# One core, a decoder of two layers: softmax attention with two heads to a slot's rows, and logits 25 heads behind the scores

## The chip, the cores and the metric

The kernel runs on one core of a Trainium2 chip. The metric is the device time of one execution in microseconds. TensorE (PE) multiplies, VectorE (DVE), ScalarE (ACT) and GpSimd (POOL) work elementwise, and SyncE (SP) issues most of the transfers. Each engine takes its instructions in the order in which they are written; semaphores tie the engines to each other.

## The reference

The program is a decoder of two layers over four sequences of 256 tokens with 128 features (T = 1,024 tokens): a gated delta rule, a gated cross attention and a mixture of experts in the first layer; linear attention, softmax cross attention and a feed-forward network with ternary weights in the second. After each of the six parts stands a residual sum and a layer norm. The change is in the softmax cross attention:

```python
# query: the decoder's tokens; key and value: ctx_1024; NUM_HEADS = 16, HEAD_DIM = 8
q = heads(query @ Wq + bq)          # 4 sequences, 16 heads, 256 tokens, 8
k = heads(ctx @ Wk + bk)
v = heads(ctx @ Wv + bv)
p = softmax(q @ k.T / sqrt(HEAD_DIM))
out = merge(p @ v) @ Wo + bo
```

## The kernel before

All intermediate results stay in the on-chip memory. Names: P = 128, T = 1,024, S = 256 tokens, NB = 4 sequences, AH = 16 heads, AD = 8 values per head, HALVES = 2 halves of 128 tokens; `ps` is the accumulation memory with eight banks of 512 floats per partition; `work` and `arena` are two large areas of on-chip memory that all stages use in turn, and `w1` holds the experts' weights, which nothing reads behind the mixture of experts.

**Queries and keys in three bf16 parts.** A float is written as the sum of three bf16 numbers (parts 0, 1, 2, largest first). A product of two such numbers is taken as six products of parts, (0,0), (0,1), (0,2), (1,0), (1,1), (2,0): `PAIRS_Q` says which part of the queries, how often, and `PAIRS_K` which parts of the keys. A head has 8 values, so six pairs are 48 rows of contraction. In a slot of the kernel before, 96 of 128 rows are used for a head: rows 0 to 47 hold the pairs, and three rows from 96 on hold the parts of the negative maximum, against ones on the key side. `Qt` and `Kt` are the slots, each of 16 heads by 256 tokens; there are three of them (`NSLOT`), so the fourth sequence takes the first one's slot again. The other rows hold zeros on one side. Scores contract rows 0 to 95 (`NR`), logits all 128.

**Where the rows come from.** The projection puts all heads' values in one column per token. Spreading them over a slot's rows is done by transfers: three per sequence for the keys, out of `k_scr` in the device memory (`load_keys`), and six for the queries, within the on-chip memory (`load_queries`); SyncE issues all of them. VectorE splits the queries of sequence 0 into parts and GpSimd those of the others (`split_queries`). Slots are cleared beforehand by ScalarE (`act_slots`) and GpSimd (`pool_clear`).

**The order of work on TensorE** is one loop in `pe_softmax`. At step t it takes scores t + AHEAD, logits t, and, in two of four steps, half of a group of value matmuls (`mix`: four heads, each on 32 columns of the array). `AHEAD` was 22 and is the distance in heads between scores and logits. Scores serve only the maxima: VectorE reduces each bank of scores to its row maxima (`maxima`), three banks take turns (`SBANK`). After 16 of them TensorE turns the maxima (`turn_max`), VectorE splits them into three parts (`parts_of_max`), and three transfers write them into the slot's last rows (`load_max`). Logits come out less the maximum, so ScalarE takes the exponential straight out of the bank and writes `Pb`, which `mix` reads. Logits have two banks (`lbank`) and, once scores are over (`WIDE`), four. `to_tokens` turns results back, VectorE divides by the sum (`normalise`), ScalarE takes banks out (`take`).

An `idle_matmul` multiplies constants into a bank that nothing reads. The kernel before has such matmuls beside other waits, none in this stage.

What TensorE waits for in this loop: `as_used` (maxima done, so the bank of scores is free), `slot_ld` (the slot is loaded), `am_row` (maxima in the slot), `ap_sb` (exponentials done).

## Time and profile before

| | |
|---|---|
| median of three runs | 478.7 us (477.23 to 485.11) |
| the profiled execution | 480.43 us, its span 478.3 us |
| mean granted clock of TensorE | 0.814 of full speed |
| TensorE matmul busy | 332.5 us, 70% |
| VectorE busy | 255.4 us, 53% |
| ScalarE busy | 157.6 us, 33% |
| GpSimd busy | 104.0 us, 22% |
| the softmax stage | 289.9 to 383.8 us of the span |

Busy shares over the whole span say little here, since each stage has another limit; the stage of the change is a fifth of the span. The page's list of costly groups gives its main loops: 64 exponentials (L1654) of 597 ns, 64 maxima (L1707) of 680 ns, scores at L1552, logits at L1575, value matmuls at L1587. Every f32 matmul shows as two records. A matmul's own duration in the profile contains its way through the array; how often one comes out is read from the distances of starts.

### The profile page before, as it was taken

Reading aid. Unit: us, or ns where it says so; the run is one execution under the profiler, and the core shown is the slowest. Engines: PE = TensorE matmul, PEld = TensorE weight load, DVE = VectorE, ACT = ScalarE, POOL = GpSimd, SP = SyncE. Lnnn points to the kernel's source line nnn. Section 1 sums busy time; section 2 is a strip of 40 time slices with the busy share of each in tenths; the row PEclk is TensorE's granted clock in tenths of the full one; section 3 lists DMA queues with packets and bytes.
Section 4 is the critical chain, followed back from the end, with each engine's and each line's share of the span. In section 5 each row is a group of like instructions: output and inputs, shape, how many; then the busy total and the mean of one; then the engine's idle time right before and its main releaser. Section 6 shows DMA issues by size and latency. Waiting matters only on the chain.

```text
span 478.3 us, 8053 instructions
## 1 busy us (share of the span) xinstructions
PE 332.5 (70%) x3040; PEld 206.8 (43%) x3041; DVE 255.4 (53%) x829; ACT 157.6 (33%) x275; POOL 104.0 (22%) x132
## 2 busy tenths in 40 slices
PE   1930166729895651994788655788787879999992
PEld 0530144516684430783466452134344454444461
DVE  3589744487568960462737766687583174000005
ACT  4698111103353030451120342125567624211220
POOL 1059998000000018678100003400000000000000
PEclk9975555566799575899689969558999999999998
DMA  8998300050000102510100061600400000000001
GB/s 143 251 204 185 102 19 19 18 175 1 0 2 10 69 6 76 157 33 8 40 1 2 1 100 25 68 10 10 59 3 2 2 1 1 0 1 0 0 0 44
DMA packets 33557, 22.11 MB, mean 46 GB/s; under 512 B 7191, under 2 KB 31135, under 8 KB 33328
## 3 DMA queue, kind: packets, MB, share of 16 engines
q1 hardware_dynamic: 32048, 20.41, 20.2%
q0 software_dynamic: 928, 1.06, 0.7%
q8 instruction: 24, 0.39, 0.3%
q10 hardware_dynamic: 544, 0.14, 0.1%
q14 instruction: 13, 0.11, 0.1%
HBM read 15.65 MB, written 4.60 MB: 42 GB/s over the span
## 4 chain that ended last, share of the span: by engine, by line
PE 53%; DVE 22%; SPq 8%; DMA 7%; issue 5%; ACT 2%; POOL 2%; DVEq 0%; ACTq 0%; POOLq 0%
PE ps L1832 11%; SPq L235 6%; PE ps L1552 4%; PE ps L355 4%; PE ps L1587 3%; DVE work L409 3%; PE ps L1575 3%; PE ps L1075 2%; DMA xNe<-in_x 2%; PE ps L578 2%; DVE ps L416 2%; PE ps L1259 2%; PE ps L1065 2%; PE ps L374 2%; PE ps L914 2%
## 5 line engine op out<-in xcount | busy, mean ns | idle before, releaser
L355 PE MATMUL ps<-cb 128*128 128x256 bf16 (+1 forms) x153 | 33.4, 386 | 41.9 <-DMA xs_scr<-xNe,pos 13.4
L1832 PE MATMUL ps<-work,arena 128*128 128x512 f32 x128 | 55.1, 592 | 0.0
L1654 ACT ACTIVATE work<-ps 128x512 f32<-128x512 f32 x64 | 36.2, 597 | 37.8 <-PE ps L1575 37.6
L1707 DVE TENSOR_REDUCE mS<-ps 128x2 f32<-128x512 f32 x64 | 40.2, 680 | 11.6 <-PE ps L1552 11.6
L355 PEld LDWEIGHTS ps<-cb 128*128 128x128 bf16 x154 | 18.3, 122 | 56.2 <-issue 16.2
L1832 PEld LDWEIGHTS ps<-work,arena 128*128 128x128 f32 x128 | 24.3, 190 | 30.6 <-issue 30.6
L348 DVE TENSOR_TENSOR zN<-ps,xNe 128x512 f32<-128x512 f32 x4 | 2.7, 686 | 63.0 <-PE ps L1841 59.7
L383 ACT COPY xT<-ps 128x512 f32<-128x512 f32 x10 | 5.8, 587 | 77.8 <-PE ps L374 77.8
L1023 POOL DMA_INDIRECT xs_scr<-xNe,pos x8 | 7.9, 988 | 97.3 <-DVE pos L1132 95.1
L1858 ACT ACTIVATE work<-ps,fsc 128x512 f32<-128x512 f32 x16 | 10.3, 688 | 45.9 <-PE ps L1832 45.9
L590 PE MATMUL ps<-cst,zN 32*128 32x32 f32 x64 | 5.2, 406 | 27.7 <-ACT work L489 27.7
L1552 PE MATMUL ps<-arena 96*128 96x256 bf16 x64 | 15.4, 341 | 11.5 <-DMA arena<-work 8.6
L1028 POOL DMA_INDIRECT y_tok<-arena x21 | 20.5, 976 | 9.4 <-DVE arena L1159 5.3
L1096 ACT ACTIVATE work<-ps,arena 128x128 f32<-128x128 f32 x42 | 13.2, 364 | 27.6 <-PE ps L1065 27.6
L1587 PE MATMUL ps<-work,arena 128*32 128x256 f32 x256 | 20.7, 398 | 1.8 <-ACT work L1654 1.8
L409 POOL TENSOR_TENSOR work<-arena,xb 128x480 f32<-128x480 f32 (+14 forms) x15 | 12.0, 802 | 27.4 <-DVEq L541 27.4
L409 DVE TENSOR_TENSOR work<-arena,ps 128x480 f32<-128x480 f32 (+14 forms) x30 | 17.4, 638 | 0.2 <-DVE ps L539 0.2
L1387 DVE TENSOR_TENSOR work<-ps,cst 128x512 f32<-128x512 f32 x16 | 11.0, 690 | 11.9 <-PE ps L1259 11.6
L590 PEld LDWEIGHTS ps<-cst,zN 32*128 32x128 f32 x64 | 4.2, 305 | 28.3 <-ACT work L489 27.8
L1075 PE MATMUL ps<-w,work 128*128 x84 | 14.9, 300 | 1.4 <-issue 1.2
L559 DVE SCALAR_TENSOR_TENSOR S<-ps,cst,lamS 128x32 f32<-128x32 f32 x56 | 10.2, 244 | 9.2 <-PE ps L608 9.2
L578 PE MATMUL ps<-work,cst 128*128 128x480 f32 (+14 forms) x60 | 14.8, 402 | 0.1
(304 smaller groups left out, 739.2 us busy)
## 6 DMA issues: line engine op xcount, KB each, us to landing
w<-in_w SPq DMA_DIRECT2D x1, 1792.0 KB, 16.6
w<-in_w SPq DMA_DIRECT2D x2, 896.0 KB, 10.0
xs_scr<-zero SPq DMA_DIRECT2D x1, 1354.5 KB, 12.8
arena<-xs_scr SPq DMA_DIRECT2D x3, 451.5 KB, 4.8
arena<-in_h1T SPq DMA_DIRECT2D x1, 1024.0 KB, 5.5
arena<-in_h2T SPq DMA_DIRECT2D x1, 1024.0 KB, 7.7
work<-in_b SPq DMA_DIRECT2D x1, 896.0 KB, 4.4
k_scr<-work SPq DMA_DIRECT2D x4, 192.0 KB, 2.4
```

The source lines that it names most:

```text
L235: e.dma_start(aN[row:row + C, 2 * b + f, :], Uall[32 * b:32 * b + C, j, :]).then_inc(u_in[f], 16)
L355: e.matmul(ps[:, bank, 0:cols], ident_bf, cb[:, P:P + cols], start=True, stop=True)
L409: e.tensor_tensor(t4, pairs, rhs[a][:, :, :, s:s + 1].broadcast_to([P, NB, nj, n]), ALU.mult).then_inc(count, 1)
L578: e.matmul(ps[:, 2 + i % 4, 0:n], K("bones"), prod[:, lag % 2, h * n:(h + 1) * n], start=True, stop=True).then_inc(n_ps, 1)
L1028: e.indirect_dma_start(y_tok, bass.IndirectOffsetOnAxis(ap=xse[:, s, D:D + 1].bitcast(U32), axis=0), ys[:, s, :], None, bounds_check=T - 1 ...
L1075: m = e.matmul(ps[:, 6 + s % 2, 0:D], hT[:, s % 4, f * P:(f + 1) * P], w2[:, f, bass.ds(k, 1), :].rearrange("p o d -> p (o d)"), start=(f ...
L1552: m = e.matmul(ps[:, SBANK[s % 3], h * S:(h + 1) * S], Qt[b % NSLOT][0:NR, 2 * hp + h, f * P:(f + 1) * P], Kt[b % NSLOT][0:NR, 2 * hp + h, ...
L1575: m = e.matmul(ps[:, lbank(t), f * S:(f + 1) * S], Kt[b % NSLOT][:, h, f * P:(f + 1) * P], Qt[b % NSLOT][:, h, :], start=True, stop=True)
L1587: m = e.matmul(ps[32 * i:32 * i + 32, 4 + g // 2, (g % 2) * S:(g % 2 + 1) * S], Vx[:, 2 * b + f, 4 * g + i, :], Pb[:, (4 * u + i) % 8, f * ...
L1654: e.activation(Pb[:, t % 8, :], ps[:, lbank(t), :], ACT.Exp).then_inc(ap_sb, 1)
L1707: e.tensor_reduce(mS[:, b % 2, 4 * hp + f:4 * hp + f + 3:2], ps[:, SBANK[s % 3], :].rearrange("p (h k) -> p h k", h=2), AX.X, ALU.max, neg ...
L1832: i = e.matmul(ps[:, j % 8, :], wt[:, k, m * P:(m + 1) * P], src[:, blk, k, :], start=(k == 0), stop=(k == 3))
```

## The change

It has these parts.
- A slot holds two heads above one another: 64 rows each, of which 48 are the pairs and three the maximum's parts. It needs half of the space, so that each of four sequences has its own, and no slot is used twice. Keys of sequences 2 and 3 lie in `w1`.
- Even heads lie in rows 0 to 63, odd ones in rows 64 to 127. Score and logits matmuls contract 64 rows. In the loop they alternate by half of the tokens: score, logits, score, logits. The distance is 25, an odd number, so that the two are always in different halves of the rows. A bank of scores now holds both halves of one head's tokens, before it held one half of two heads'.
- The projections of queries and keys write even and odd heads to different sides (`by_side`), in two matmuls of 64 columns each. Stores to `k_scr` are eight for four, loads of keys 24 for 12, of queries 12 per sequence for 6 (half the size), of maxima 6 for 3.
- Queries of sequence 0 don't go through transfers: 24 matmuls with a selecting matrix (`spread`) put them on their rows, and ScalarE copies the four banks into the slot. Sequence 2's queries and half of the first maxima are issued by ScalarE.
- Behind the turning of the first maxima stand four unread matmuls of 512 columns, and one of 256 in each step until the first logits.
- Clears of slots are all on GpSimd, with the selecting matrix. The column of ones in the values is set by VectorE, and three waits of TensorE that others imply are gone.

```diff
-        NR = 96
+        NR = 3 * 16
...
+        HP = AH // 2
+        Q_all = arena[:, 4 * T:8 * T]
+        K_early = work[:, 9 * T:11 * T]
+        K_late = w1_flat[:, 0:2 * T]
...
-        AHEAD = 22
+        AHEAD = 25
         SBANK = (0, 1, 7)
+        QBANK = (7, 4, 5, 6)
         HBANK = (7, 0)
-        WIDE = NB * AH - AHEAD + 4
+        WIDE = 44
...
+        def by_side(e, bank, weight, tokens):
+
+            for i in range(2):
+                m = e.matmul(ps[64 * i:64 * i + 64, bank, :], weight[:, i::2], tokens, start=True, stop=True)
+            return m
...
         def pool_clear(e):
-            e.wait_ge(kp_out, 16 * NB)
-            e.memset(Qs_raw[2], 0.0).then_inc(slot_clear, 1)
-            e.memset(Ks_raw[1], ONES).then_inc(slot_clear, 1)
+            e.wait_ge(kp_out, 16 * 2 * NB)
+            e.memset(K_early, ONES).then_inc(slot_clear, 1)
+            e.memset(K_late, ONES).then_inc(slot_clear, 1)
+            e.memset(Q_all[:, T:], 0.0).then_inc(slot_clear, 1)
+            e.memset(sel_raw, 0.0).then_inc(slot_clear, 1)
...
+            for c in range(3):
+                e.wait_ge(qp_ok[0], c + 1)
+                for h in range(HP):
+                    m = e.matmul(ps[:, QBANK[h // 2], h % 2 * S:(h % 2 + 1) * S], spread[:, c, h, :], qp[:, c, 0:S],
+                                 start=(c == 0 and h % 2 == 0), stop=(c == 2), skip_group_check=True)
+                    if c == 2 and h % 2:
+                        m.then_inc(q0_ps, 1)
             e.wait_ge(av_sb, 1)
             e.wait_ge(aq_sb, 2)
...
+            def score(s, f):
+
+                b, h = divmod(s, AH)
+                q = slice(h % 2 * 64, h % 2 * 64 + 64)
+                m = e.matmul(ps[:, SBANK[s % 3], f * S:(f + 1) * S], Qt[b][q, h // 2, f * P:(f + 1) * P], Kt[b][q, h // 2, :],
+                             start=True, stop=True)
...
+            def logits(t, f):
+
+                b, h = divmod(t, AH)
+                q = slice(h % 2 * 64, h % 2 * 64 + 64)
+                m = e.matmul(ps[:, lbank(t), f * S:(f + 1) * S], Kt[b][q, h // 2, f * P:(f + 1) * P], Qt[b][q, h // 2, :],
+                             start=True, stop=True)
...
-                    score(s)
+                    score_ready(s)
+                if t >= 0:
+                    logits_ready(t)
+                for f in range(HALVES):
+                    if s < NB * NSJ:
+                        score(s, f)
+                    if t >= 0:
+                        logits(t, f)
                 if s % NSJ == 1 and 0 < s // NSJ <= NB:
                     turn_max(s // NSJ - 1)
+                if t < 0 and s > NSJ:
+                    for i in range(4 if s == NSJ + 1 else 1):
+                        idle_matmul(e, 3, 2 * S if s == NSJ + 1 else S)
                 if t >= 0:
-                    logits(t)
...
+            for k in range(HP // 2):
+                e.wait_ge(q0_ps, k + 1)
+                e.copy(Qt[0][:, 2 * k:2 * k + 2, :], ps[:, QBANK[k], :].rearrange("p (h t) -> p h t", t=S)).then_inc(q0_sb, 1)
+            load_queries(e, 2)
+            load_max(e, 0, (1,))
...
+            e.wait_ge(slot_clear, 2)
+            for b in range(NB):
+                load_keys(e, b)
+            load_queries(e, 1)
+            load_max(e, 0, (0,))
+            load_queries(e, 3)
+            for b in range(1, NB):
+                load_max(e, b, (0, 1))
```

How the instructions lie in the two kernels is shown at three places. TensorE, from the turning of the normed tokens to the second score (L1541 and L1498 are the query projection, L1561 the spreading, L1552 and L1582 the scores, `slot_ld0` the landing of a slot's transfers, `av_sb` the values). Before:

```order
L374 MATMUL ps<-cst,xNe 128x128 [waits ln_out] x7
L1541 MATMUL ps<-xT,axw 128x512 [waits xt_sb] x2
L1552 MATMUL ps<-arena 128x256 [waits slot_ld0,aq_sb,av_sb]
L1552 MATMUL ps<-arena 128x256 x5
L1552 MATMUL ps<-arena 128x256 [waits as_used]
```

Now:

```order
L375 MATMUL ps<-cst,xNe 128x128 [waits ln_out] x7
L1498 MATMUL ps<-xT,axw 64x512 [waits xt_sb]
L1498 MATMUL ps<-xT,axw 64x512
...
L1561 MATMUL ps<-work,w 128x256 [waits qp_ok_first,slot_clear]
L1561 MATMUL ps<-work,w 128x256 x7
L1561 MATMUL ps<-work,w 128x256 [waits qp_ok_first]
...
L1582 MATMUL ps<-work,arena 128x256 [waits slot_ld0,first_queries_spread,aq_sb,av_sb]
L1582 MATMUL ps<-work,arena 128x256 x5
L1582 MATMUL ps<-work,arena 128x256 [waits as_used]
```

24 matmuls stand where the wait for six transfers was, and the first score waits for the copies out of their banks.

TensorE in the middle, from the turning of the second sequence's maxima (L1560, L1591) to the first value matmuls behind it (L1587, L1623; L1575 and L1610 are the logits). Before:

```order
L1560 MATMUL ps<-cst,mS 32x128 [waits as_used]
L1575 MATMUL ps<-arena 128x256 [waits ap_sb]
L1575 MATMUL ps<-arena 128x256
L1552 MATMUL ps<-work 128x256 [waits as_used]
L1552 MATMUL ps<-work 128x256
L1575 MATMUL ps<-arena 128x256 [waits ap_sb]
...
L1552 MATMUL ps<-work 128x256 [waits as_used]
...
L1575 MATMUL ps<-arena 128x256 [waits ap_sb]
...
L1587 MATMUL ps<-work,arena 32x256 [waits ap_sb]
```

Now:

```order
L1591 MATMUL ps<-cst,mS 32x128 [waits as_used]
L1582 MATMUL ps<-w,arena 128x256 [waits ap_sb,as_used]
L1610 MATMUL ps<-arena,work 128x256
L1582 MATMUL ps<-w,arena 128x256
L1610 MATMUL ps<-arena,work 128x256
L1623 MATMUL ps<-work,arena 32x256 [waits ap_sb]
L1623 MATMUL ps<-work,arena 32x256 x3
L1582 MATMUL ps<-w,arena 128x256 [waits ap_sb,as_used]
```

Score and logits alternate, and value matmuls follow the turning one step later, before two.

ScalarE, from the first queries (L1644, L1681) to the first exponential (L1654, L1692). Before:

```order
L1638 ACTIVATE arena<-cst 128x2048 x3
L1638 ACTIVATE work<-cst 128x2048
L383 COPY work<-ps 128x512 [waits xt_ps] x2
L1644 ACTIVATE work<-ps,bq 128x512 [waits aq_ps,bq_ok]
L1644 ACTIVATE work<-ps,bq 128x512 [waits aq_ps]
L1654 ACT_TABLE_LOAD [waits pool_q_step]
L1654 ACTIVATE work<-ps 128x512 [waits at_ps] x2
```

Now:

```order
L1681 ACTIVATE work<-ps,bq 128x512 [waits aq_ps,bq_ok]
L1681 ACTIVATE work<-ps,bq 128x512 [waits aq_ps]
L1685 CAST arena<-ps 128x512 [waits first_queries_spread_ps] x4
L1803 DMA arena<-work 8x8x256 [waits qp_ok_rest,slot_clear]
L1803 DMA arena<-work 8x8x256 x5
L1803 DMA arena<-work 8x8x256 [waits qp_ok_rest]
...
L1811 DMA arena<-mb 1x16x128 [waits am_parts] x3
L1692 ACT_TABLE_LOAD
L1692 ACTIVATE work<-ps 128x512 [waits at_ps] x8
```

Four clears are gone from the head of it; four copies, twelve transfers of queries and three of maxima stand ahead of the exponentials.

## Rows read from the trace of the kernel before

**Rows 1.** Stretches: length, busy PE, PEld, DVE, ACT, POOL, clock, DMA.
```profile
289.90:302.30 12.40, 3.83 (x12) 1.61 (x13) 5.54 (x15) 3.83 (x5) 7.72 (x16) 0.77 0.33 42
302.30:317.80 15.50, 13.47 (x48) 3.81 (x49) 14.19 (x28) 0.00 (x0) 2.06 (x1) 0.50 0.41 44
...
345.60:362.20 16.60, 14.91 (x148) 7.84 (x149) 12.33 (x26) 10.51 (x18) 0.00 (x0) 1.00 0.01 2
...
331.00:334.00 3.00, 3.00 (x19) 1.36 (x17) 1.68 (x3) 0.90 (x2) 0.00 (x0) 0.50 0.00 0
```

**Rows 2.** The chain that ended last: start, length, what.
```profile
295.74 0.65 DVE work L1671
...
296.71 0.61 SPq L1763
297.36 4.83 DMA arena<-work
302.33 9.15 PE ps L1552 x32
...
317.80 0.43 PE ps L1575 x2
```

**Rows 3.** Timeline around the first scores.
```profile
293.93 7.99 SPq L1763 DMA_DIRECT2D arena<-work  x12
...
296.30 1.27 DVE L1695 TENSOR_TENSOR arena<-ps,abr 128x512 f32<-128x512 f32 x2
...
302.95 9.66 DVE L1707 TENSOR_REDUCE mS<-ps 128x2 f32<-128x512 f32 x16 [5.37 <-PE ps L1552]
...
317.60 0.64 PE L1575 MATMUL ps<-arena 128*128 128x256 bf16 x2
```

**Rows 4.** Timeline of one period of four heads.
```profile
321.45 0.39 PE L1575 MATMUL ps<-arena 128*128 128x256 bf16 x2
...
321.77 0.64 PE L1587 MATMUL ps<-work,arena 128*32 128x256 f32 x8
...
322.35 0.39 PE L1552 MATMUL ps<-work,arena 96*128 96x256 bf16 x2
...
323.46 0.39 PE L1552 MATMUL ps<-work,arena 96*128 96x256 bf16 x2
...
323.69 0.38 PE L1575 MATMUL ps<-arena 128*128 128x256 bf16 x2
...
324.11 1.09 ACT L1654 ACTIVATE work<-ps 128x512 f32<-128x512 f32 x2 [0.52 <-PE ps L1575]
...
324.76 0.39 PE L1575 MATMUL ps<-arena 128*128 128x256 bf16 x2
```

**Rows 5.** Timeline of the second sequence's turning of maxima.
```profile
327.00 0.27 PE L1560 MATMUL ps<-cst,mS 128*32 128x128 f32 x1
...
329.62 0.39 PE L1552 MATMUL ps<-work 96*128 96x256 bf16 x2 [1.69 <-DVE mS L1707]
```

**Rows 6.** Timeline, the score that waits for a reloaded slot.
```profile
345.65 0.39 PE L1552 MATMUL ps<-arena 96*128 96x256 bf16 x2 [2.94 <-DMA arena<-arena]
```

**Rows 7.** Timeline, value matmuls at the lower clock.
```profile
331.62 1.08 PE L1587 MATMUL ps<-work,arena 128*32 128x256 f32 x8
```

**Rows 8.** Timeline, first logits without scores, last value matmuls.
```profile
361.29 0.39 PE L1575 MATMUL ps<-work 128*128 128x256 bf16 x2
...
378.66 1.07 PE L1587 MATMUL ps<-work,arena 128*32 128x256 f32 x16 [0.69 <-ACT work L1654]
```

**Rows 9.** Timeline, 32-row and 128-row matmuls of one size.
```profile
263.13 0.75 PE L1259 MATMUL ps<-arena,work 32*128 32x128 f32 x16
...
284.12 1.95 PE L1534 MATMUL ps<-axw,ctxT 128*128 128x128 f32 x16
```

**Rows 10.** Timeline, a clear on GpSimd and ScalarE's copy.
```profile
226.51 1.83 POOL L1520 MEMSET work<- 128x2048 f32 x1
...
244.21 1.01 ACT L1325 COPY arena<-ps 128x1024 f32<-128x1024 f32 x1 [2.17 <-PE ps L1229]
```

More of the change, by code:

```diff
@@ L1467, in decoder @@
         kstep = sem("k_split_step")
[L1468 removed]
+        slot_ld = [sem(f"slot_ld{b}") for b in range(NB)]
+        q0_ps = sem("first_queries_spread_ps")
+        q0_sb = sem("first_queries_spread")
         as_ps = sem("as_ps")
@@ L1789, in decoder, with load_keys @@
-        EARLY.update(values=pe_values, pe_keys=pe_keys, act_keys=act_keys, pool_keys=pool_keys, pool_clear=pool_clear, sync_keys=sync_keys, act_slots=act_slots)
+        def load_keys(e, b):
+            for i in range(2):
+                row = 64 * i
+                for c, n in PAIRS_K:
+                    e.dma_start(Kt[b][row:row + n * AD, :, :].rearrange("p h t -> p (h t)"),
+                                k_scr[b, i, c:c + n].rearrange("c d n -> (c d) n")).then_inc(slot_ld[b], 16)
+                    row += n * AD
```

166 lines of the change are left out of this document (69 added, 97 removed).

## The prediction

> **What bounds the kernel now.** The busy time by stretch comes first [rows 1]. The stage that the change rewrites runs from 289.9 to 383.8 us. TensorE is busy for 3.8 of the first 12.4 us, so the start is a wait, and then works at a granted clock of 0.50 (1.2 GHz) up to 317.8 us. From 345.6 to 362.2 us it is busy for 14.9 of 16.6 us at 1.00 (2.4 GHz), with VectorE at 12.3 and ScalarE at 10.5. So TensorE leads, with the others close behind.
>
> The chain of waits around the start names the wait [rows 2]: VectorE has the third part of the first sequence's queries at 296.39, SyncE needs 0.61 us for an issue, the transfer lands 4.83 us later, and the first score runs at 302.33. Then VectorE's maxima set the pace, 16 in 9.66 us, 0.60 each [rows 3]. The first logits run at 317.60.
>
> The timeline of one period of four heads shows the middle [rows 4]. A pair of logits at 321.45, four value matmuls (eight records) at 321.77, the next score at 322.35, the third head's score at 323.46 and logits at 323.69, and at 324.76 logits again, after a wait for an exponential. A period is 324.76 - 321.45 = 3.31 us, 0.83 per step. Inside it the last 1.07 us (323.69 to 324.76) isn't TensorE's work: with two banks for logits, logits t + 2 need exponential t, and that takes 0.55 us behind matmul and release. So half of the period is TensorE's work and a third a round trip through ScalarE.
>
> Three stalls lie on top. Each sequence's maxima are turned and split, during which VectorE reduces nothing: 327.00 to 329.62, of which 1.69 us idle [rows 5]. The fourth sequence takes a used slot, and score 48 waits 2.94 us for it [rows 6]. And once the clock falls: it is 0.50 from 331 to 334 us [rows 1], and the value matmuls at 331.62 show 1.08 us in place of 0.64 [rows 7]. The last 22 steps, without scores, run from 361.29 to 378.66 [rows 8], 0.79 per step.
>
> **The change part by part.** Times count from the profiled execution: span 478.3 us, its own time 480.4, the median 478.7. I take differences and subtract them from the median.
>
> *Start.* Six query loads of sequence 0 go. In their place stand 24 matmuls of 256 bf16 columns on TensorE, in three groups of 8, and four copies on ScalarE. Two groups run beside VectorE's splitting, which goes on until 296.4. The third can start at 296.4; its first two take 0.22 (a pair at 2.4 GHz, 323.46 to 323.69) to 0.43 at 1.2 GHz (the pair at 317.80 [rows 2]), then a release and a copy of 0.55 to 0.6: about 297.5. But scores also wait for the values, which VectorE adds right behind its split: 296.30 + 1.27 = 297.57 [rows 3], plus a new memset of 128 columns, for which I take 0.3. The later one is the values, so scores start near 298.1, 4.2 us earlier. Their side of the ledger: query projections in two halves of 64 columns, which cost nothing if the halves overlap as the 32-column value matmuls do (four times 256 f32 columns in 0.57 us), and up to 0.87 us more if not. I take 0.3.
>
> *Distance 25 in place of 22.* Three more steps of scores alone at VectorE's 0.60 is +1.8. Before, scores to first logits was 317.60 - 302.33 = 15.27; now 17.07. First logits at 298.1 + 17.1 = 315.2, 2.4 earlier. The unread matmuls (4 of 512 columns, 7 of 256) stand where VectorE splits maxima or has the slower pace: at half clock a score and one of them are 0.43 + 0.21 = 0.64 us beside 0.60, so seven cost at most 0.3, hidden at full clock. Without cover they would cost 1.7 + 1.5 us. What they should bring is a full clock at the first logits. The first five steps then go at the round trip's 1.07 / 2 = 0.54, in 2.7 us, where before they took 321.45 - 317.60 = 3.85: -1.1.
>
> *The middle.* Before, steps 5 to 41 run from 321.45 to 361.29: 39.84 us for 37. Now there are 34, steps 5 to 38.
> - All four sequences have a slot, so the 2.94 us go. Late next would be sequence 1's twelve smaller loads. Before, twelve larger ones are issued from 293.93 in 7.99 us [rows 3]; at that pace the last goes out at 301.9 and, with the 4.83 us, lands at 306.7, 1.0 us before score 16 at 298.1 + 9.6 = 307.7. ScalarE issues twelve as well (8 us by the same row) while it has nothing to do.
> - Three fewer steps of 0.83: -2.5.
> - Heads lie in 64 rows and a score and a logits matmul use opposite halves. Is that an overlap? Sixteen records of 32-row matmuls, four row groups in turn, take 0.75 us; sixteen 128-row ones of the same size take 1.95 [rows 9]. So row groups do run beside each other, and I price a step's four matmuls at 0.24 us for 0.45. But it saves only where TensorE's work counts: in two of four steps, since the other two hang on the 1.07 us. New period: 2 x (0.24 + 0.09 + 0.57) + 1.07 + 0.04 = 2.91 us, 0.10 less per step, times 34: -3.4. The bounds are 0 (no overlap) and 0.22 per step, -7.5 (the round trip shrinks too).
> - Distance 25 puts a group of value matmuls (0.57) right behind the turning of maxima, where only logits stood: two stalls shorter by 0.57, -1.1.
>
> 39.84 - 2.94 - 2.5 - 3.4 - 1.1 = 29.9. Step 39 starts at 315.2 + 2.7 + 29.9 = 347.8.
>
> *The tail.* 25 steps in place of 22. The extra ones cost one of 0.73 with two banks and two of about 0.58 (ScalarE's 0.55 and a gap) with four: +1.9; the third stall, at the last maxima, is covered by 0.5. 378.66 - 361.29 = 17.4 becomes 18.8, the end 366.6 in place of 378.66: 12.0 earlier.
>
> *Taken back.* TensorE is less busy at full clock (about 1.6 of 2.9 us, and stalls remain), so I allow one more fall of the clock than before: at half clock a period is 2 x (0.43 + 1.1) + 2 x 0.43 = 3.9, so a stretch like the 3.4 us before 334 costs 0.9. With 0.3 for the projections and 0.3 for GpSimd, whose clearing grows from 3.7 us to near 10 (8,704 columns at 1.83 us per 2,048 [rows 10], and six small copies). That begins at about 224.8 and ends near 235, ahead of the copy at 244.21 that waits for GpSimd's next memset, but beside VectorE's norm operations. ScalarE's four clears vanish; it waited for heads behind them, so that is 0. Six more key loads and four stores, issued early on an idle queue: 0. Sum: -12.0 + 1.5 = **-10.5 us: 468.2**.
>
> **A rule weighed.** The 32-row records say that row groups overlap, 2.6 times faster for four. The Trainium skill, "TensorEngine Tiling (Array Packing)", Theoretical Speedup, puts a contraction of at most 64 at up to twice. Taken for the whole stage it would be worth the 7.5 us bound; my sum holds the round trip against it.
>
> **The rivals.**
> 1. *The halves pay in full.* If releases shorten with the matmuls, the middle saves 7.5 and not 3.4, and the clock doesn't fall: 463. Against it: a head's two logits matmuls lie on one half, so the later still ends as late. 0.08.
> 2. *No overlap*, no other cost: 471.6. Different banks and different weights speak for overlap, the 32-row form is only akin. 0.12.
> 3. *The clock stays at half* through the middle, since VectorE's pace leaves TensorE idle: 0.25 more for each of 34 steps, and 1.1 for the first five, is +9.6 - 0.9: 477. For it: 302.3 to 317.8 stayed at 0.50 with TensorE 13.5 of 15.5 us busy. Against: at half clock the middle is solid work, and four microseconds behind the first logits the value matmuls of 321.77 already take the short 0.57. 0.12.
> 4. *Sequence 1's loads are late*, as two queues now issue at once: up to 3 us, 471. 0.10.
> 5. *Slower: every change of half costs as a change of shape does.* From logits to value matmuls there are 0.32 us, of which the pair takes 0.23: a gap of 0.09. Four changes in each of 39 steps and one in each of the last 25 are 181, 16.3 us, and the 3.4 of the overlap are lost: 468.2 + 19.7 = 488. It makes the kernel slower from (10.5 - 3.4) / 181 = 0.04 us per change. Against it: the 32-row records switch group within 0.75 us for sixteen. 0.05.
>
> The Trainium skill, same page, Key Properties, says that changing the tiling mode, not just the tile, drains the engine. By that rule rival 5 stays out, since the two halves are one mode, and the switches to value matmuls are as many as before; the 0.75 us agree for four groups of 32.
>
> **How the numbers follow.** The forecast case has 0.53 and its own range 465 to 472: 468. Two per cent is 9.6 us, or 469.1, about what a measurement of this kernel can tell from no change, for its three runs spread from 477.2 to 485.1. Faster: two thirds of the forecast, rival 1 and a little of rivals 2 and 4: 0.48. Slower by over 2%: half of rival 5, and what I haven't seen: 0.05. The rest, 0.47, is within. The range leaves out rival 5 and half of rivals 1 and 3: 463 to 477.
>
> **What would show it.** The first maximum at about 298.7 and no query transfer in the chain before it; first logits at 315; no wait of the 49th score for a transfer; four score and logits matmuls in about 0.24 us at full clock and a period near 2.9 us; the first exponential at a clock of 1.00; maxima of the last head at about 348; the last exponential near 367. If the period stays at 3.3, the overlap failed; if ScalarE's wait in the period is gone, rival 1 holds; if the granted clock is 0.50 behind the first logits for long, rival 3. A start of scores after 299.5 would mean that values or copies were priced too low.

## The result, and the profile after

The changed kernel takes 473.45 us, the median of 20 runs (470.81 to 476.4); beside it the kernel before took 479.22 (20 runs, 476.02 to 485.11). The ratio is 0.9894, with a 95% interval from 0.9872 to 0.9915: 5.1 us faster by the ratio, 5.8 by the medians. The forecast was 468.0 and 10.5 us. The direction was right and the time lies in the range, but about half of the forecast gain did not come. The profiled execution has a span of 472.5 us.

Times inside the stage are compared from an anchor, TensorE's first turning of normed tokens (L374, now L375) at 289.90 us before and 291.20 after; the 1.3 us between them arose in earlier stages.

The stretches of the kernel after (length, busy PE, PEld, DVE, ACT, POOL, clock, DMA), to be held against [rows 1]:

```profile
299.20:317.50 18.30, 16.56 (x64) 4.37 (x66) 16.46 (x31) 2.46 (x4) 6.12 (x10) 0.62 0.25 50
317.50:324.00 6.50, 5.82 (x47) 1.70 (x48) 5.00 (x8) 3.85 (x7) 0.00 (x0) 0.51 0.12 30
324.00:340.00 16.00, 12.20 (x154) 4.39 (x150) 12.80 (x28) 11.34 (x20) 0.00 (x0) 1.00 0.01 3
340.00:352.60 12.60, 9.74 (x125) 3.57 (x117) 11.10 (x23) 8.51 (x15) 0.00 (x0) 1.00 0.02 3
352.60:373.00 20.40, 15.89 (x171) 6.12 (x171) 3.51 (x13) 14.91 (x27) 0.00 (x0) 1.00 0.02 3
```

TensorE led before, with 14.9 of 16.6 us; now VectorE leads in both stretches of the middle, 12.8 of 16.0 and 11.1 of 12.6, with TensorE at 12.2 and 9.7. The full clock comes only at 323.9, 6.4 us behind the first logits (317.5), so nearly all of the second row is at half clock. Before, it came 3.0 us behind them (at 320.6), and 5.1 us behind them in a second profile of the kernel before.

The chain at the start, against [rows 2] (start, length, what):

```profile
297.20 0.64 DVE work L1709
...
297.91 0.17 DVE arena L1730
298.07 1.12 DVE arena L1733 x2
...
299.25 0.45 PE ps L1582 x4
```

No transfer stands in it: queries are split (L1709), the ones are set (L1730), the values are added (L1733), and the first score runs, 8.05 us behind the anchor for 12.43 before.

TensorE's timeline, against [rows 3] and [rows 4] (start, length, line, operation, shapes, count, and in brackets the idle time ahead with its releaser):

```profile
313.15 0.61 PE L1582 MATMUL ps<-work,arena 64*128 64x256 bf16 x2
313.69 0.40 PE L356 MATMUL ps<-cb 128*128 128x256 bf16 x1
314.01 0.61 PE L1582 MATMUL ps<-work,arena 64*128 64x256 bf16 x2
...
317.48 0.39 PE L1582 MATMUL ps<-work,arena 64*128 64x256 bf16 x1
317.48 0.39 PE L1610 MATMUL ps<-arena,work 64*128 64x256 bf16 x1
...
320.78 0.37 PE L1582 MATMUL ps<-work,arena 64*128 64x256 bf16 x1
...
325.42 0.64 PE L1623 MATMUL ps<-work,arena 128*32 128x256 f32 x8
327.06 0.28 PE L1582 MATMUL ps<-w,arena 64*128 64x256 bf16 x1 [1.00 <-DVE mS L1745]
...
327.38 0.64 PE L1623 MATMUL ps<-work,arena 128*32 128x256 f32 x8
...
329.48 0.64 PE L1623 MATMUL ps<-work,arena 128*32 128x256 f32 x8
330.05 0.28 PE L1582 MATMUL ps<-w,arena 64*128 64x256 bf16 x1
330.06 0.28 PE L1610 MATMUL ps<-arena,work 64*128 64x256 bf16 x1
330.17 0.27 PE L1582 MATMUL ps<-w,arena 64*128 64x256 bf16 x1
330.18 0.27 PE L1610 MATMUL ps<-arena,work 64*128 64x256 bf16 x1
330.37 0.64 PE L1623 MATMUL ps<-work,arena 128*32 128x256 f32 x8
...
332.15 0.27 PE L1582 MATMUL ps<-w,arena 64*128 64x256 bf16 x1 [0.54 <-DVE mS L1745]
...
332.47 0.64 PE L1623 MATMUL ps<-work,arena 128*32 128x256 f32 x8
...
352.60 0.61 PE L1610 MATMUL ps<-arena,w 64*128 64x256 bf16 x4
...
372.58 1.07 PE L1623 MATMUL ps<-work,arena 128*32 128x256 f32 x16 [0.69 <-ACT work L1692]
```

What there is to see:
- Ahead of the first logits a step is 0.86 us long (313.15 to 314.01): two scores in 0.54, the unread matmul (L356) in 0.32.
- At 330.05 and 330.17 score and logits start in pairs, 0.01 us apart, and the value matmuls follow 0.32 us behind the first of the four. The halves overlap.
- A period is 332.47 - 329.48 = 2.99 us, 3.31 before. In it TensorE waits 0.54 us, now for VectorE's maxima.
- Steps with scores end at 352.60, and the last value matmuls start at 372.58: 19.98 us for 25 steps.
- No score waits for a transfer.

Waits from 317 to 373 us (in total, times, the longest):

```profile
PE ps L1582 <- DVE mS L1745: 5.6, 8, 1.1
...
DVE mS L1745 <- PE ps L1582: 3.3, 11, 0.8
PE ps L1623 <- ACT work L1692: 3.1, 5, 1.1
...
PE ps L1582 <- ACT work L1692: 1.2, 3, 0.5
```

The kernel before, from 317 to 379 us (L1707 are the maxima, L1552 the scores):

```profile
DVE mS L1707 <- PE ps L1552: 6.2, 13, 1.3
...
PE ps L1552 <- DVE mS L1707: 1.7, 1, 1.7
```

Scores now wait 5.6 us for maxima, 1.7 before, and maxima 3.3 us for scores, 6.2 before: the balance between TensorE and VectorE has turned. Over the whole stage the page has 20.1 us of idle time ahead of the exponentials, 37.8 before.

| from the anchor | before | after | difference | forecast |
|---|---|---|---|---|
| to the first score | 12.43 | 8.05 | -4.4 | -4.2, and 0.3 back |
| to the first logits | 15.27 | 18.23 | +3.0 | +1.8 |
| the first five steps | 3.85 | 3.30 | -0.6 | -1.1 |
| to the end of scores | 39.84 | 31.82 | -8.0 | -9.9, and 0.9 back |
| tail, to the last value matmuls | 17.37 | 19.98 | +2.6 | +1.4 |
| sum | 88.76 | 81.38 | -7.4 | -10.8 |

### The profile page after: what moved, and what is told of

It reads as the page before. It is cut to its first block, busy times and chain, and to the rows that moved or that the text cites. A ratio compares the mean times of both kernels' runs of the same rounds, so it can differ in the third digit from the quotient of the medians.

```text
span 472.5 us, 8226 instructions
## 1 busy us (share of the span) xinstructions
PE 336.2 (71%) x3084; PEld 200.6 (42%) x3084; DVE 256.7 (54%) x830; ACT 152.4 (32%) x275; POOL 109.6 (23%) x139
## 4 chain that ended last, share of the span: by engine, by line
PE 56%; DVE 26%; issue 5%; DMA 4%; POOL 4%; ACT 3%; SPq 1%; DVEq 0%; POOLq 0%; ACTq 0%
PE ps L1866 12%; PE ps L356 4%; PE ps L1582 4%; PE ps L1623 3%; DVE work L410 3%; PE ps L579 3%; DVE mS L1745 3%; PE ps L375 2%; POOL y_tok L1029 2%; DVE S L560 2%; DVE ps L417 2%; PE ps L1259 2%; PE ps L609 2%; PE ps L915 2%; PE ps L598 2%
## 5 line engine op out<-in xcount | busy, mean ns | idle before, releaser
L356 PE MATMUL ps<-cb 128*128 128x256 bf16 (+1 forms) x165 | 37.0, 377 | 39.3 <-DMA xs_scr<-xNe,pos 12.0
L356 PEld LDWEIGHTS ps<-cb 128*128 128x128 bf16 x165 | 18.7, 117 | 57.5 <-issue 18.7
L1692 ACT ACTIVATE work<-ps 128x512 f32<-128x512 f32 x64 | 35.9, 597 | 20.1 <-PE ps L1610 19.2
L349 DVE TENSOR_TENSOR zN<-ps,xNe 128x512 f32<-128x512 f32 x4 | 2.8, 692 | 63.3 <-PE ps L1873 59.7
L1623 PE MATMUL ps<-work,arena 128*32 128x256 f32 x256 | 21.1, 406 | 3.1 <-ACT work L1692 3.1
L1582 PE MATMUL ps<-work,arena 64*128 64x256 bf16 x64 | 16.5, 370 | 2.7 <-DVE mS L1745 1.7
L1709 POOL CAST work<-work 128x256 bf16<-128x256 f32 x9 | 3.5, 404 | 58.6 <-ACT work L1681 58.2
L410 DVE TENSOR_TENSOR work<-arena,ps 128x480 f32<-128x480 f32 (+14 forms) x30 | 16.6, 589 | 0.2 <-DVE ps L540 0.2
L579 PE MATMUL ps<-work,cst 128*128 128x480 f32 (+14 forms) x60 | 15.8, 424 | 0.0
L1582 PE MATMUL ps<-w,arena 64*128 64x256 bf16 x64 | 11.4, 271 | 6.1 <-DVE mS L1745 4.9
```

The source lines that it names most:

```text
L356: e.matmul(ps[:, bank, 0:cols], ident_bf, cb[:, P:P + cols], start=True, stop=True)
L410: e.tensor_tensor(t4, pairs, rhs[a][:, :, :, s:s + 1].broadcast_to([P, NB, nj, n]), ALU.mult).then_inc(count, 1)
L579: e.matmul(ps[:, 2 + i % 4, 0:n], K("bones"), prod[:, lag % 2, h * n:(h + 1) * n], start=True, stop=True).then_inc(n_ps, 1)
L1582: m = e.matmul(ps[:, SBANK[s % 3], f * S:(f + 1) * S], Qt[b][q, h // 2, f * P:(f + 1) * P], Kt[b][q, h // 2, :], start=True, stop=True)
L1623: m = e.matmul(ps[32 * i:32 * i + 32, 4 + g // 2, (g % 2) * S:(g % 2 + 1) * S], Vx[:, 2 * b + f, 4 * g + i, :], Pb[:, (4 * u + i) % 8, f * ...
L1692: e.activation(Pb[:, t % 8, :], ps[:, lbank(t), :], ACT.Exp).then_inc(ap_sb, 1)
```

## The experiments

In each kernel the stage is read at four places: VectorE's first write of normed tokens (half a microsecond ahead of the anchor above), its first maximum, ScalarE's first exponential and its last. "First maximum to first exponential" was 15.3 us before and is 18.5 in the changed kernel; "first to last exponential" was 59.7 and is 53.8. Diffs are against the changed kernel where nothing else is said. The medians of the kernel before that were measured beside the experiments lie between 476.92 and 479.33 us, so kernels of different sections compare by their ratios rather than by their medians.

### Where the unread matmuls' price lies

The first theory: an unread matmul of 128 rows between scores of 64 rows costs more than its columns, because the shape of the array changes, and lengthens the way to the first logits. The rival: they are hidden, as forecast, and the first logits are late for another reason.

```diff
-                if t < 0 and s > NSJ:
-                    for i in range(4 if s == NSJ + 1 else 1):
-                        idle_matmul(e, 3, 2 * S if s == NSJ + 1 else S)
```

> The changed kernel without the eleven unread matmuls ahead of the first logits; nothing else is touched. Theory A (the unread matmuls sit in the way: at the half clock a step of a 64-row score pair and a 128-row unread one takes 0.87 us where VectorE's pace is 0.60, and they don't bring a full clock at the first logits): first logits 17.1 us behind the first score in place of 18.2, the clock rises no later in steps than now, the kernel 0.5 to 1.2 us faster, about 472.5. Theory B (they pay by an earlier rise of the clock, at 323.8 us in the changed kernel): first logits also come earlier, but the clock rises at least 3 us later behind them, and the kernel is the same or up to 1.5 us slower, 473.5 to 475.

Measured: 471.96 us (471.17 to 473.32), ratio 0.9859, 0.9815 to 0.9904. From first maximum to first exponential 16.7 us, 1.8 less. The clock is at 0.50 until 322.8, 6.3 us behind the first exponential; in the changed kernel until 323.9, 5.7 us behind it. So for 1.8 us of delay the unread matmuls bring the full clock at most 0.6 us earlier in the work, and from the first exponential to the last maximum the two kernels take 34.4 and 34.2 us.

The second kernel keeps them, but on 64 rows, in the half that the score doesn't use:

```diff
+                    r = slice(64 * ((s + 1) % 2), 64 * ((s + 1) % 2) + 64)
...
-                        idle_matmul(e, 3, 2 * S if s == NSJ + 1 else S)
+                        n = 2 * S if s == NSJ + 1 else S
+                        e.matmul(ps[:, 2 + (s + 1) % 2, 0:n], ident_bf[r, :], cb[r, P:P + n], start=True, stop=True)
```

> The changed kernel with its eleven unread matmuls on 64 rows (the half that the step's score doesn't use, each half with its own bank) in place of 128 rows; columns and count are the same. If the 0.87 us step contains a stop for the change between 64-row and 128-row shapes (theory A), the step falls to VectorE's 0.60 and the first logits come 17.1 to 17.4 us behind the first score; kernel 0.8 to 1.2 us faster than the changed one. If the 0.87 us is plain work of 0.43 + 0.21 and a release (theory B), the step stays above 0.8 unless the two halves overlap.

Measured: 471.57, ratio 0.9844 (0.9797 to 0.9891), 16.7 us again. Its timeline:

```profile
311.00 0.39 PE L1656 MATMUL ps<-cb 64*128 64x256 bf16 x1
311.18 0.80 PE L1582 MATMUL ps<-work,arena 64*128 64x256 bf16 x2
311.60 0.39 PE L1656 MATMUL ps<-cb 64*128 64x256 bf16 x1
```

With as many columns a step takes 0.60 us (311.00 to 311.60), VectorE's pace, for 0.86. The edit changes two things at once: the unread matmul no longer has another shape, and it lies beside the scores instead of between them. How the 0.86 divide is worked out from columns: at half clock two scores and an unread matmul, one behind another, are 3 x 0.21 = 0.64 us, only 0.04 above VectorE's pace; the 0.86 hold 0.22 more, which is 0.11 per change of shape. The first theory holds. By the way to the first logits the changed kernel's unread matmuls are a loss of 1.8 us; the kernels' times say 1.5 to 2.4, with intervals that overlap the changed kernel's. The Trainium skill, "TensorEngine Tiling (Array Packing)", Key Properties, says that changing the tiling mode drains the engine. The trace agrees in so far as time is lost where the shape changes, 0.11 us each at 1.2 GHz. The page gives no figure.

### What the overlap is worth, and through what

An even distance puts score and logits on the same half of the rows, so they can't overlap:

```diff
-        AHEAD = 25
+        AHEAD = 24
```

> The changed kernel with a distance of 24 in place of 25: score and logits of a step then lie in the same half of the rows, so that nothing can overlap, and the rest is nearly as it was. Theory A (overlap is real and saves about 0.1 per step, only in the two of four steps where TensorE's work counts): the four matmuls of a step take 0.45 us for 0.23, a period of four heads without other stalls 3.3 us for 3.0, step 0 comes 0.6 to 0.9 earlier, the kernel is 2 to 3 us slower, about 476. Theory B (VectorE or ScalarE sets the pace and the overlap is hidden): period near 3.0 and the kernel within 1 us of the changed one.

Measured: 484.44 us (482.75 to 486.7, and one execution of 500.4), ratio 1.012 (1.0064 to 1.0176): slower than before the change. Its two stretches of the middle:

```profile
324.00:341.00 17.00, 14.72 (x97) 5.09 (x93) 9.31 (x18) 6.84 (x12) 0.00 (x0) 0.50 0.01 2
341.00:360.00 19.00, 15.44 (x157) 7.41 (x155) 13.94 (x29) 12.10 (x20) 0.00 (x0) 0.98 0.01 2
```

The granted clock is 0.50 from 300.9 to 341.8 us, 41 us, 26 of them behind the first logits, with TensorE busy for 14.72 of 17 us. At the full clock the four matmuls then start one behind another:

```profile
343.09 0.27 PE L1582 MATMUL ps<-w,arena 64*128 64x256 bf16 x1 [0.93 <-ACT work L1692]
343.20 0.27 PE L1610 MATMUL ps<-arena,work 64*128 64x256 bf16 x1
343.31 0.27 PE L1582 MATMUL ps<-w,arena 64*128 64x256 bf16 x1
343.42 0.27 PE L1610 MATMUL ps<-arena,work 64*128 64x256 bf16 x1
343.62 0.64 PE L1623 MATMUL ps<-work,arena 128*32 128x256 f32 x8
```

0.53 us from the first to the values, for 0.32 overlapped: 0.21 per step, as priced (0.24 for 0.45). But the loss is 11 us, more than the overlap's own share. Is it the clock or something else? A further kernel has the same order and the same distance, but contracts all 128 rows, so its scores and logits are the sums of two heads. Nothing else differs from the kernel of distance 24:

```diff
-                m = e.matmul(ps[:, SBANK[s % 3], f * S:(f + 1) * S], Qt[b][q, h // 2, f * P:(f + 1) * P], Kt[b][q, h // 2, :],
+                m = e.matmul(ps[:, SBANK[s % 3], f * S:(f + 1) * S], Qt[b][:, h // 2, f * P:(f + 1) * P], Kt[b][:, h // 2, :],
...
-                m = e.matmul(ps[:, lbank(t), f * S:(f + 1) * S], Kt[b][q, h // 2, f * P:(f + 1) * P], Qt[b][q, h // 2, :],
+                m = e.matmul(ps[:, lbank(t), f * S:(f + 1) * S], Kt[b][:, h // 2, f * P:(f + 1) * P], Qt[b][:, h // 2, :],
```

> The run at distance 24 again, same instructions in the same order, but every score and logits matmul contracts all 128 rows (so each sums the two heads of its slot: this part of the computation is changed). In the run at distance 24 the clock stayed at 0.50 for 24 us behind the first logits with TensorE busy for 87% of it. Theory C (a stream of 64-row matmuls that don't overlap leaves the clock at half, and one of 128 rows does not): here the clock rises within 7 us behind the first logits as in the kernel before, and the kernel takes 474 to 478 us, 6 to 10 less than the 484.4 of that run. Theory D (the clock stayed low for another reason: stalls, the distance, chance): the clock stays at half as long, 483 to 485.

Measured: 473.27 us (470.67 to 474.69), ratio 0.9901 (0.9864 to 0.9939). The same stretch:

```profile
324.00:341.00 17.00, 15.24 (x153) 7.95 (x149) 13.10 (x28) 10.51 (x19) 0.00 (x0) 1.00 0.02 4
```

The matmuls of 128 rows start 0.11 us apart too, without an overlap, and the clock is at 1.00; it was low only from 301.8 to 308.7. It isn't one profile's chance: over the whole span the mean granted clock is 0.790 to 0.806 in the executions of distance 24 (without that of 500.4), and 0.836 to 0.841 in all six with 128 rows. So 11 us lie between two kernels whose only difference is how many rows a matmul uses, and what differs in their profiles is the clock. More rows in use also mean fewer changes of shape, at the unread and the value matmuls; which of the two the clock hangs on is not shown. The direct share of the overlap can be read from this kernel's middle and one with overlap at nearly the same clock: from first exponential to last maximum it takes 37.9 us for 40 steps, 0.95 each, and the kernel with doubled unread matmuls below takes 32.8 for 39, 0.84 each. That is 0.11 per step, for 0.10 forecast; the two differ in the rows used as well, so it is no pure measure.

Held against the changed kernel, it also shows that the halves bought little in the end: without overlap but with an early full clock and one step less of distance, the time is the same (ratios 0.9901 and 0.9894).

### A shorter distance

```diff
-        AHEAD = 25
+        AHEAD = 21
```

> The changed kernel with a distance of 21 (odd, and in the same place of the period as 25), three unread steps in place of seven. Theory A (each step of distance costs its 0.87 us ahead of the first logits and 0.6 to 0.8 at the end of the tail, and only the landing of the first maxima limits it): first logits 14.5 to 15.5 us behind the first score, the tail of logits alone 21 steps and not 25, kernel 2 to 3 us faster, 470.5 to 471.5. Theory B (the maxima rows of the later sequences then land too late, as six small transfers follow one another): a wait of 1 to 3 us at the first logits of sequences 1 to 3, and the kernel is the same or slower.

Measured: 483.8 us (481.48 to 486.74, and one execution of 491.0), ratio 1.0117 (1.0062 to 1.0172). The waits of TensorE from 317 to 373 us (in total, times, the longest):

```profile
PE ps L1582 <- DMA arena<-mb: 4.3, 2, 2.3
...
PE ps L1610 <- DMA arena<-mb: 2.6, 1, 2.6
```

The first exponential comes 15.0 us behind the first maximum, 3.5 earlier than in the changed kernel, but logits of later sequences wait 6.9 us for the transfers of maxima into the slots, of which there are now six for three. (Two of the waits are shown at L1582, the score, since it is the step's first matmul and stands behind the wait for the logits.) With each of the three the clock falls: it is 0.50 from 329.4 to 339.6, from 349.8 to 353.2 and from 366.9 to 370.3. So 21 is too short a distance for these transfers; 23 was not tried.

### An earlier full clock

Would more unread matmuls, of the right shape, bring the clock up in time? One of 512 columns in each step ahead of the first logits, on 64 rows:

```diff
-                if t < 0 and s > NSJ:
+                if t < 0:
+                    r = slice(64 * ((s + 1) % 2), 64 * ((s + 1) % 2) + 64)
                     for i in range(4 if s == NSJ + 1 else 1):
-                        idle_matmul(e, 3, 2 * S if s == NSJ + 1 else S)
+                        e.matmul(ps[:, 2 + (s + 1) % 2, :], ident_bf[r, :], cb[r, P:P + 2 * S], start=True, stop=True)
```

> The changed kernel with unread matmuls of 64 rows and 512 columns in the half of the rows that the step's score leaves free, one in each of the 25 steps before the first logits, four behind the turning. At half clock one takes 0.43 us beside the score pair's 0.43, so it should cost nothing. Theory C (two busy halves keep or bring the full clock): the clock is 1.00 at the first logits, the first eight steps go at 0.55 to 0.8 instead of 0.9, kernel 1 to 2 us faster than the run with 64-row unread matmuls, 469.5 to 470.5. Theory D (how many rows are busy doesn't matter, only stretches without a gap do): the clock rises no sooner than in that run, 471.6 give or take 0.7.

Measured: 472.53, ratio 0.986 (0.982 to 0.9901). The clock fell later, at 306.7 (303.5 in the changed kernel), but fell, until 323.8: no gain over the kernel without any. Two in each step (`else 2`):

> As the run with one unread matmul of 512 columns in each step before the first logits, with two: 0.43 us of the 0.60 at full clock, 0.85 at half clock. Theory C: the full clock that the stage begins with is held from the first score, nothing is delayed, and first logits come at full clock; kernel 469 to 470.5. If the clock falls all the same, each step takes 0.85 us, up to 24 x 0.25 = 6 us lost, though a solid stretch should bring it back within some 7 us: 472 to 476.

Measured: 470.68 us (469.67 to 471.17), ratio 0.984 (0.9806 to 0.9875). The clock is low from 312.4 to 315.8 only. The middle and the tail:

```profile
315.00:348.00 33.00, 25.46 (x309) 9.03 (x307) 28.33 (x58) 23.64 (x41) 0.00 (x0) 0.99 0.04 10
348.00:369.00 21.00, 16.89 (x163) 6.11 (x159) 3.52 (x13) 14.62 (x27) 0.00 (x0) 0.92 0.01 2
```

From first exponential to last maximum it takes 32.8 us, the changed kernel 34.2: the late clock costs the changed kernel 1.4 us. In the tail the clock fell once (353.4 to 356.8), and it is 21.0 us long for 19.6. Two more kernels look at the tail, both with the doubled unread matmuls. Four banks for logits four heads earlier:

```diff
-        WIDE = 44
+        WIDE = 40
```

> The run with two unread matmuls of 64 rows in every step before the first logits, with WIDE at 40 in place of 44: logits use four banks from step 42 on, where before they did from 46. In the changed kernel the tail of 25 steps took 20.0 us where I summed 18.8. Theory A (the later banks are the reason: steps 39 to 45 hang on the round trip of two banks): tail 0.5 to 1 us shorter, kernel 469.5 to 470.5. Theory B (the stall at the last maxima and ScalarE's own 0.55 to 0.6 set it): no change beyond 0.3 us.

Measured: 469.99 us (469.57 to 471.16), ratio 0.9835 (0.9791 to 0.9879), the tail 19.3 us at a clock of 1.00. And, on top of that, an unread matmul in every second step of the tail:

```diff
+                    if s >= NB * NSJ and t % 2 == 0 and t < NB * AH - 2:
+                        e.matmul(ps[:, 7, 0:2 * S], ident_bf[64:128, :], cb[64:128, P:P + 2 * S], start=True, stop=True)
```

> As the run with WIDE at 40, and in the tail one unread matmul of 64 rows and 512 columns in every second step, in the half that the step's logits don't use. Theory C (without scores the 64-row logits don't overlap, and the clock can fall in the tail, as it did at 352.9 in the run with two unread matmuls): no stretch at 0.50 between the first logits and the end of the stage, the time from the last maxima to the last exponential at 19.0 to 19.7 and not 21.0, the kernel 0.5 to 1.5 us faster than the run with WIDE at 40. Theory D: the dip was chance, or the extra 0.2 us per two steps lie on the path: the same or 1 us slower.

Measured: 470.49 us (468.46 to 473.18), ratio 0.9836 (0.9785 to 0.9886), the tail 20.1 us. Nothing is gained where the clock was full already; whether unread matmuls would have prevented the one fall in the tail stays open, as it didn't come back without them. In this profile the clock fell in the middle instead (323.9 to 327.3), and from first exponential to last maximum it takes 34.2 us for 32.7 with `WIDE = 40` alone: again 1.5 us for a fall of 3.4 us. Where it stays at the full clock, the tail takes 0.77 to 0.80 us per step. The kernel with doubled unread matmuls and `WIDE = 40` has the lowest median of this study, 3.5 us below the changed kernel's; its interval and the changed kernel's just overlap, and it can't be told from the other two with doubled unread matmuls.

### The start

The queries of sequence 0 go back to transfers, twelve as for the other sequences, and the 24 matmuls and four copies go:

```diff
-            for c in range(3):
-                e.wait_ge(qp_ok[0], c + 1)
-                for h in range(HP):
-                    m = e.matmul(ps[:, QBANK[h // 2], h % 2 * S:(h % 2 + 1) * S], spread[:, c, h, :], qp[:, c, 0:S],
-                                 start=(c == 0 and h % 2 == 0), stop=(c == 2), skip_group_check=True)
...
-                    e.wait_ge(slot_ld[b], 16 * (18 if b else 6))
+                    e.wait_ge(slot_ld[b], 16 * 18)
...
+            load_queries(e, 0)
```

> The changed kernel with the spreading of sequence 0's queries undone: twelve transfers on SyncE as for the others, no matmuls with the selecting matrix, no copies on ScalarE. My sum had the start 4.2 us earlier by the spreading, and the trace showed 4.4 (first score 8.05 us behind the first turned token, 12.43 before). All theories: first score 12 to 15 us behind it, since twelve issues stand where six stood, and the kernel 4 to 7 us slower than the changed one, 477.5 to 480.5. If it is less than 3, something behind hid the transfers.

Measured: 482.08 us (479.5 to 483.28), ratio 1.0091 (1.0061 to 1.0121). The end of the chain's way to the first score:

```profile
303.01 0.70 SPq L1790
...
303.75 3.53 DMA arena<-work
...
307.42 0.64 PE ps L1572 x4
```

Eleven issues in a row stand in it. The first maximum comes 16.5 us behind the first normed tokens, for 9.0 in the changed kernel and 13.5 before. (Behind the first logits it is as the changed kernel: 54.3 us from first to last exponential for 53.8.) In a layout that needs twelve transfers in place of six, leaving them in would have turned the change into a loss of 4; spreading by TensorE is worth some 8 us here.

### Does the order within a step matter?

The change alternates score and logits by half of the tokens. Here both scores stand ahead of both logits:

```diff
                 for f in range(HALVES):
                     if s < NB * NSJ:
                         score(s, f)
+                for f in range(HALVES):
                     if t >= 0:
                         logits(t, f)
```

> The changed kernel with the order score, score, logits, logits inside a step in place of score, logits, score, logits; distance 25, so the pairs still lie in opposite halves. Theory A (matmuls start in order, so one half waits until the other half's second has started): three lengths of 0.11 instead of two, 0.33 us per step at full clock for 0.23, and about half of the overlap's 0.1 per step is lost, kernel 1 to 3 us slower than the changed one; more if the clock stays low longer, as it did at distance 24 (11 us). Theory B (a half's queue is looked into ahead, as the 32-row records suggest with 2.6 for four groups): the four still take about 0.23 us and the kernel is the same within 0.7 us.

Measured: 473.24 us (12 runs, 471.45 to 475.46), ratio 0.9916 (0.9885 to 0.9946), the same as the changed kernel. Its timeline in the middle:

```profile
328.82 0.28 PE L1582 MATMUL ps<-w,arena 64*128 64x256 bf16 x1
328.83 0.28 PE L1610 MATMUL ps<-arena,work 64*128 64x256 bf16 x1
328.94 0.27 PE L1582 MATMUL ps<-w,arena 64*128 64x256 bf16 x1
328.95 0.27 PE L1610 MATMUL ps<-arena,work 64*128 64x256 bf16 x1
```

The first logits matmul starts 0.01 us behind the first score, and 0.11 ahead of the second score, which stands before it in the program: within TensorE the rule that instructions start as written does not hold here. The alternation that the change writes out is not needed, only the odd distance.

### The kernel before, once more

> The kernel before once more, for a second profile: how much of the differences outside the stage is chance. In its first profile the stage from the first normed token to the last exponential took 89.2 us and all the rest of the span 389.1; in the changed kernel 81.8 and 390.7. If the changed parts outside the stage (key projection by sides, eight stores, GpSimd's longer clears, key loads) cost anything, the rest stays at or under 389.1 here; if it was chance, it comes out between 387 and 391.6, as in the runs so far.

The kernel before, unchanged, with a profile of its own: 479.25 us (12 runs, 476.14 to 483.13), ratio 1.0021 (0.9988 to 1.0054). Its own profile differs from the one that the prediction rests on. TensorE's timeline at the slot's second use, and the chain ahead of the first score:

```profile
344.83 0.39 PE L1552 MATMUL ps<-arena 96*128 96x256 bf16 x2 [0.89 <-DMA arena<-arena]
```

```profile
297.30 0.61 SPq L1763
...
297.96 6.08 DMA arena<-work
...
304.17 1.98 PE ps L1552 x8
```

The wait for the reloaded slot is 0.89 us, not the 2.94 of [rows 6]; the clock doesn't fall again once it is full at 324.5, where [rows 1] has 3 us at 0.50; and the transfer at the start takes 6.08 us, not the 4.83 of [rows 2]. From the first normed tokens to the last exponential: 87.2 us here, 88.6 in the profile before, 81.2 in the changed kernel's, 81.5 in that with the pairs in turn. The gain is then somewhere between 5.7 and 7.4 us in the stage. What lies outside the stage is 389.1 and 389.7 us in the two profiles before, and from 386.9 to 391.6 in the twelve with the change, their mean 389.6: no loss elsewhere can be seen within this spread.

## Why the prediction was half right

The mechanisms of the gain came as forecast: no transfer ahead of the first score, no used slot, an overlap of the halves. What failed are the sizes of three terms that the sum set against it. The unread matmuls, put at nothing, cost 1.8 us on the way to the first logits; behind them the pace is VectorE's and the clock is late; and the longer tail cost 2.6 us for 1.4. Besides, the sum took a stall of 2.94 us as fixed that a second profile shows at 0.89.

**Start: right.** -4.4 us for -4.2, by the steps named. The projections by sides cost 0.07 (1.19 us to ScalarE's start for 1.12), not 0.3; so matmuls that write 64 columns to opposite sides overlap as well.

**Distance 25 and the unread matmuls: the step that failed first.** "Seven cost at most 0.3, hidden" was worked out from columns alone. The measured way to the first logits grew by 3.0 us for 1.8, since each change of shape costs 0.11 at half clock and a step became 0.86 us long. I had cited the Trainium skill's rule on changes of mode ("TensorEngine Tiling (Array Packing)", Key Properties) against rival 5, and had not put it to these matmuls, which are the place where the change brings new alternations of the mode. The runs without them, and with them on 64 rows, take this term back (16.7 us for 18.5). And "what they should bring is a full clock at the first logits" stood as a hope in the sum: the clock was at half there in both of these kernels too.

**The first five steps: wrong pace.** They took 3.30 us for 2.7, and the clock is not the reason: the two kernels that have the full clock at their first logits, the one with unread matmuls in the tail and the one with 128 rows, take 3.0 and 3.4 us for them. The sum let these steps hang on the round trip through ScalarE, 0.54 each. In the changed kernel's trace two of them wait for VectorE's maxima (0.39 and 0.29 us), whose pace of 0.60 makes 3.0 us of five steps.

**The clock: a quarter of rival 3.** It stayed at half 6.4 us behind the first logits, not throughout. That cost 1.4 us in the middle, for the 0.9 that I had taken back. But rival 3 was nearer than its 0.12 said: with one step less of distance the clock stays at half for 26 us behind the first logits, and the kernel is slower than before. I took its cause to be VectorE's pace, which leaves TensorE idle; the runs show that it goes with the rows: scores and logits of 64 rows without overlap stayed at half with TensorE 87% busy, those of 128 rows did not.

**The overlap: right in its direct share.** 0.11 per step for 0.10, four matmuls in 0.32 us to the values. The period came out at 2.99 us for 2.91, and what stands against the bound of 0.22 is not ScalarE's round trip alone, as the sum had it: in the middle (324.0 to 352.6 us) TensorE waits 4.9 us for maxima and 1.2 for exponentials. The sum watched ScalarE alone, while VectorE was at 12.3 of 16.6 us in [rows 1] and had to come next. The rival of no overlap fell at 330.05, rival 1 with the period, rival 5 with the 0.01 us between opposite halves.

**The slot's reload: right that it goes, wrong in size.** One profiled execution showed 2.94 us, another 0.89. The stall of one sample went into the sum as a constant.

**The stalls behind turned maxima: partly.** They shrank to 1.00 us of idle ([rows 5] has 1.69), but what stands between two value matmuls there is 1.96 us (325.42 to 327.38) for 0.89 elsewhere (329.48 to 330.37).

**The tail: mis-sized.** I priced the three extra steps at ScalarE's 0.55 to 0.73, +1.4 in all; measured +2.6. The plainest price was in [rows 8]: 17.37 / 22 = 0.79 per step, times 25 is 19.7, against 19.98 measured. The steps of a tail go in fours, bound to exponentials and values in turn, so an extra one costs the mean and not the leanest of its parts; that is read from the one trace, no run tries it apart.

**Rival 4: fell.** The loads of sequence 1 are never waited for. GpSimd's 0.3 us could not be found either way.

By these steps the forecast's 10.8 us in the stage lose 1.2 at the first logits, 0.6 in the first five steps, 1.0 in the middle and 1.2 in the tail, and get back 0.5 at the start: 7.3, as profiled. The spans of the two profiles lie only 5.8 us apart, since 1.6 us came on outside the stage (390.7 for 389.1, within the spread of the other profiles). Part of the way from 7.4 to the measured 5.1 to 5.8 is then that the profile of before was a long one: 1.4 us longer to the last exponential than the second, and the changed kernel's 0.3 shorter than its twin with the pairs in turn. Which of the executions is typical, two profiles on each side can't settle.

## What to carry to other kernels

Where a kernel packs small matmuls into parts of the array, what stands between them should have their shape: count changes of shape, filler matmuls included, and not only columns. Before you trust a gain on TensorE, ask which clock it will be granted; here a change of one in a distance moved the kernel by 11 us through the clock, and the busy share didn't tell it. Take a stall that hangs on a transfer from two profiled executions, and price steps added to a loop at the loop's mean.

## What the runs showed of the hardware

- A wait for one and the same transfer differed between two executions of one kernel: 2.94 and 0.89 us for a reloaded slot, 4.83 and 6.08 us from issue to landing at the start.
- A change between matmuls of 64 and of 128 rows cost 0.11 us each at 1.2 GHz (worked out: a step of 0.86 us with two changes, for 0.64 of columns).
- Matmuls on opposite halves of the rows, into different banks, start within 0.01 us of each other; on the same half 0.11 apart at 2.4 GHz with 256 columns.
- A matmul on the other half starts ahead of one that stands before it in the program and waits for its own half (328.83 against 328.94). The Trainium skill, "TensorE: Matmul & The Clock Gate", Step-by-step, says that matmuls stay in program order; here the start times in the trace don't.
- The clock stayed at 0.50 for 41 us, the last 26 of them with 64-row score and logits matmuls one after another, TensorE busy 14.72 of 17 us, and was 1.00 with 128-row ones in the same order (15.24 of 17) and with overlapped 64-row ones (12.20 of 16). The mean granted clock of every execution agrees (0.790 to 0.806 against 0.836 to 0.841, but for one of 500.4 us with 0.771). Whether the rows in use are the cause, or something that goes with them, these runs don't tell.
